# Window masks made in the first stage, first attention row loaded in the projections, landmark values in bursts of two chunks with the flips in the loop

## The edit

The masks (`hot` and `bad`) are made in the `load` stage, on VectorE and ScalarE, and `hot_rows` is stored there. In `qkv0`, `bad` goes into both slots of the k window at the start, and the first band of q and k is loaded once the first two groups are stored. To make room, the weights and the buffers `xn`, `v_sb` and `zeros` lie in the area of the residual. In `lmv` the product with v runs for two chunks at a time, with four buffers for the transposed chunk, and reads v in place without a staged copy; the flips are run in the heads of the second group, in banks of their own; the loop over groups is unrolled in full. The loads of the key and query parts write every third partition in place of 32 neighbouring ones.

```diff
 # load_and_group_stats
+                sp.dma_start(row_bad[:, :], ...).then_inc(bad_landed, 16)
+                sp.wait_ge(cleared, 1)
+                    for c in range(TC):
+                        sp.dma_start(col_bad[p0:p0 + QC, :, COL0[c]:COL0[c] + WC], ...).then_inc(bad_landed, 16)
...
+                act.wait_ge(bad_landed, 16 * (1 + TC))
+                nc.scalar.copy(k.bad[HOT0:, :, :], col_bad[HOT0:, :, :]).then_inc(cols_set, 1)
+                act.wait_ge(cols_set, 1)
+                nc.scalar.copy(k.bad[HOT0:HOT0 + QR, :, :], rows_of.to_broadcast([QR, WR, SIDE])).then_inc(bad_made, 1)
...
+                pool.wait_ge(hot_made, 1)
+                for i in range(TR):
+                    pool.dma_start(k.hot_rows[i].bitcast(F32), hot[HOT0:, kind, :, :, :]...).then_inc(hot_stored, 16)
...
+                pool.wait_ge(hot_stored, 16 * TR)
...
+                dve.wait_ge(const_landed, 16)
+                make_hot()
 # new helpers, used by qkv0 and na
+def load_window_part(k, eng, i, s, part, landed):
+    for of, parts, to, cols in ((k.q_parts, Q_PARTS, k.na_q, GRP), (k.k_parts, K_PARTS, k.na_k, WR * SIDE)):
+        eng.dma_start(to[part:P:PARTS + 1, s, :, :].bitcast(F32),
+                      of[parts[part], :, bass.ds(GRP * i, cols)].rearrange("(h d) n -> d h n", d=DH).bitcast(F32)).then_inc(landed, 16)
+def load_hot_rows(k, pool, i, s):
+    hot0 = PARTS * DH
+    pool.dma_start(k.na_q[PARTS:P:PARTS + 1, s, :, :].bitcast(F32),
+                   k.hot_rows[bass.ds(i, 1), :, :].rearrange("o p n -> p o n").bitcast(F32).to_broadcast([P - hot0, HEADS, GRP])
+                   ).then_inc(k.high_landed[s], 16)
 # neighbourhood_qkv
+        def first_row_stored(eng):
+            eng.wait_ge(pad_stored, 96)
+            eng.wait_ge(qk_stored[0], 64)
+            eng.wait_ge(qk_stored[1], 64)
...
+                first_row_stored(pool)
+                load_window_part(k, pool, 0, 0, 2, k.high_landed[0])
+                load_hot_rows(k, pool, 0, 0)
...
+                for s in range(2):
+                    sp.dma_start(k.na_k[PARTS:P:PARTS + 1, s, :, :].bitcast(F32), k.bad[...]...).then_inc(k.bad_set, 16)
                 for b, i in pairs(sp):
...
+                    if b == 0 and isinstance(i, int) and i == 0:
+                        first_row_stored(sp)
+                        for part in range(2):
+                            load_window_part(k, sp, 0, 0, part, k.qk_landed[0])
 # neighbourhood_attention: the same work leaves the start of the stage
-                sp.dma_start(row_bad[:, :], ...
-                load_qk(0, 0)
-                sp.wait_ge(bad_made, 1)
-                for s in range(2):
-                    sp.dma_start(k_w[PARTS:P:PARTS + 1, s, :, :].bitcast(F32), ...
-                pool.wait_ge(hot_made, 1)
-                load_high(0, 0)
-                make_hot()
 # load_key_parts, and the same in load_query_parts
-        pool.dma_start(k.k_w[part * DH:(part + 1) * DH, h, :],
+        pool.dma_start(k.k_w[part:PARTS * DH:PARTS, h, :],
 # landmark_values_and_conv
-        probs_t = sb("probs_t", [P, 2, GRP])
-        v_w = sb("v_w", [P, 2, TB, DH])
+        probs_t = sb("probs_t", [P, 4, GRP])
...
+        def buffer(h, c):
+            return (NS * h + c) % 4
         def groups(eng):
-            return turns(eng, NGR, 1, 1)
+            return range(NGR)
...
                 def values(n, h, c):
                     if c == 0:
-                        pe.wait_ge(v_staged, HC * n + h + 1)
                         wait(pe, b3_ready, HC * n + h - 1)
-                    wait_copied(pe, HC * n + h, c)
+                    if c % 2 == 0:
+                        wait_copied(pe, HC * n + h, c)
+                        wait_copied(pe, HC * n + h, c + 1)
                     for t in range(GT):
-                        last = nc.tensor.matmul(banks[...], v_w[:, h % 2, blk, :],
-                                                probs_t[:, c % 2, t * P:(t + 1) * P],
+                        last = nc.tensor.matmul(banks[...], k.v1[:, n, blk, h * DH:(h + 1) * DH],
+                                                probs_t[:, buffer(h, c), t * P:(t + 1) * P],
...
+                def flips(h):
+                    for f in (2 * h, 2 * h + 1):
+                        if f == 0:
+                            pe.wait_ge(toep_landed, 32)
+                        wait(pe, flipped, f - 1)
+                        nc.tensor.matmul(banks[:, W_BANK + f % 2, 0:TOEP], flip[:, :], toep[:, f, :],
+                                         start=True, stop=True).then_inc(flip_done, 1)
...
                             transpose(n, h, c)
-                            if c:
+                            if c in (2, 4):
+                                values(n, h, c - 2)
                                 values(n, h, c - 1)
-                            elif (x := before(n, h)):
+                            elif c == 0 and (x := before(n, h)):
+                                values(*x, NS - 2)
                                 values(*x, NS - 1)
...
+                        if n == 1:
+                            flips(h)
 # copies of both engines
-                    wait(dve, pv_done, m - 1)
+                    wait(dve, pv_done, m - 3)
 # scalar
-                            stage_values(*x)
+                        if n == 1:
+                            for f in (2 * h, 2 * h + 1):
+                                act.wait_ge(flip_done, f + 1)
+                                nc.scalar.copy(toep[:, f, :], banks[:, W_BANK + f % 2, 0:TOEP]).then_inc(flipped, 1)
```

More of the change, by code:

```diff
@@ L161, in load_and_group_stats @@
         group_avg = sb("group_avg", [P, P])
+        HOT0, MID = PARTS * DH, 2 * TC
+        hot = sb("hot", [P, 3, TC, QR, QC], F32R)
+        col_bad = sb("col_bad", [P, WR, SIDE], BF16)
+        row_bad = sb("row_bad", [QR, KEYS], BF16)
+        cleared, bad_landed, cols_set, bad_made = sem("cleared"), sem("bad_landed"), sem("cols_set"), sem("bad_made")
+        hot_made, hot_stored = sem("hot_made"), sem("hot_stored")
         const_landed, avg_landed = sem("const_landed"), sem("avg_landed")
@@ L180, in _ @@
                         sp.dma_start(k.wout0[:, :, :], k.w_out0.rearrange("(j p) n -> p j n", p=P)).then_inc(avg_landed, 16)
+                sp.dma_start(row_bad[:, :], bass.AP(k.mask_dram.tensor, (MID + 1) * QT * KEYS, [[QC * KEYS, QR], [1, KEYS]]).bitcast(BF16)
+                             ).then_inc(bad_landed, 16)
+                sp.wait_ge(cleared, 1)
+                with nc.allow_non_contiguous_dma(reason="rows of eighteen mask values, once"):
+                    for c in range(TC):
+                        p0 = HOT0 + QR + (c % 2) * QC
+                        sp.dma_start(col_bad[p0:p0 + QC, :, COL0[c]:COL0[c] + WC],
+                                     bass.AP(k.mask_dram.tensor, (MID + c) * QT * KEYS, [[KEYS, QC], [0, WR], [1, WC]]).bitcast(BF16)
+                                     ).then_inc(bad_landed, 16)
                 sp.dma_start(k.w_in[:, :, :], k.w_qkv1.rearrange("(i p) d -> p i d", p=P)).then_inc(k.w1_landed, 16)
@@ L216, in _ @@
                         last.then_inc(x_copied, 1)
+                act.wait_ge(bad_landed, 16 * (1 + TC))
+                nc.scalar.copy(k.bad[HOT0:, :, :], col_bad[HOT0:, :, :]).then_inc(cols_set, 1)
+                act.wait_ge(cols_set, 1)
+                rows_of = row_bad[:, :].rearrange("p (r c) -> p r c", c=WC)[:, :, 0:1]
+                nc.scalar.copy(k.bad[HOT0:HOT0 + QR, :, :], rows_of.to_broadcast([QR, WR, SIDE])).then_inc(bad_made, 1)
             @block.gpsimd
             def _(pool):
+                nc.gpsimd.memset(col_bad[HOT0:, :, :], 0.0).then_inc(cleared, 1)
+                pool.wait_ge(cleared, 1)
                 nc.gpsimd.memset(neg_half[:, :], -0.5).then_inc(half_ready, 1)
                 nc.gpsimd.memset(k.neg_half[:, :], -0.5).then_inc(half_ready, 1)
+                pool.wait_ge(hot_made, 1)
+                for i in range(TR):
+                    kind = 1 if i % (TR // B) == 0 else 2 if i % (TR // B) == TR // B - 1 else 0
+                    pool.dma_start(k.hot_rows[i].bitcast(F32), hot[HOT0:, kind, :, :, :].rearrange("p c r x -> p (c r x)").bitcast(F32)
+                                   ).then_inc(hot_stored, 16)
                 pool.wait_ge(half_ready, 2)
@@ L224, in _, with make_hot @@
                 nc.gpsimd.tensor_tensor(k.gn_scale[:, :], square[:, :], neg_half[:, :], ALU.pow).then_inc(rstd_ready, 1)
+                pool.wait_ge(hot_stored, 16 * TR)
             @block.vector
             def _(dve):
+                def make_hot():
+                    for par in range(2):
+                        of_col = k.ident[HOT0:, HOT0 + QR + par * QC:HOT0 + QR + (par + 1) * QC].unsqueeze(1)
+                        for kind, pieces in enumerate((((0, QR, None),), ((0, 3, 3), (3, QR, None)), ((0, 5, None), (5, QR, 4)))):
+                            for r0, r1, to in pieces:
```

(88 more changed lines are left out.)

8 lines of the change are left out of this document (1 added, 7 removed).

## What the kernel has to compute

```python
# layer 1: group norm, then 7x7 neighbourhood attention, 8 heads of 32
qkv = group_norm(x) @ w_qkv ; q = q / sqrt(32)
logits = einsum(q, k[7x7 clipped neighbourhood]) ; attn = softmax(logits)
x = x + (attn @ v[same neighbourhood]) @ w_out
# layer 2: Nystrom attention on the 2304 tokens of an image, 128 landmarks m of 18 tokens
q_l, k_l = landmark means of q and k
attn1 = softmax(q k_l^T) ; attn2 = softmax(q_l k_l^T) ; attn3 = softmax(q_l k^T)
out = attn1 @ pinv(attn2) @ (attn3 @ v)           # attn3 @ v: 16 pairs of image and head
out = out + conv33(v, w_res)                      # 33 taps along the tokens, per head
t = t + out @ w_out.T + b_out
# layer 3: mixture of 8 experts, 2 of them used, exact gelu
```

## Where the time went without the edit

| what | before |
|---|---|
| device time, median of 3 runs | 1510.83 us (1510.35 to 1511.84) |
| profiled execution, its own time / its span | 1513.73 us / 1512.2 us |
| TensorE matmuls busy, share of the span | 1357.2 us, 90% |
| VectorE busy | 995.8 us, 66% |
| ScalarE busy | 735.5 us, 49% |
| GpSimd busy | 368.1 us, 24% |
| mean granted TensorE clock | 0.944 |
| data moved by the DMA engines | 144.80 MB, mean 96 GB/s |

### One profiled run, no edit

The page is one execution under the profiler, slowest core; times in us unless marked ns, Lnnn a source line. Parts: engine busy times, 40 slices in busy tenths (PEclk is TensorE's granted clock), DMA queues, the critical chain, the costliest instruction groups (busy, mean ns, idle before and its releaser), DMA issues. The chain is left out here.

```text
span 1512.2 us, 31971 instructions
## 1 busy us (share of the span) xinstructions
PE 1357.2 (90%) x10316; PEld 1200.5 (79%) x10316; DVE 995.8 (66%) x2272; ACT 735.5 (49%) x1968; POOL 368.1 (24%) x522
## 2 busy tenths in 40 slices
PE   3991989999799769999999899997599999999998
PEld 3991767777589659965568799994399999999998
DVE  4551998999699664467731588885356656666654
ACT  3551877888556325556641466662233333333332
POOL 1002122222121165003100355552122213222210
PEclk7996899999989969999989999998799999999999
DMA  6688787878211046026600000000300100200000
GB/s 208 235 312 275 232 258 249 271 261 272 78 53 53 4 164 182 13 68 137 138 1 0 5 1 1 2 0 1 100 12 1 56 22 21 77 1 0 11 21 31
DMA packets 100544, 144.80 MB, mean 96 GB/s; under 512 B 15195, under 2 KB 86171, under 8 KB 98915
## 3 DMA queue, kind: packets, MB, share of 16 engines
q1 hardware_dynamic: 88546, 105.64, 21.2%
q0 software_dynamic: 11904, 37.97, 9.5%
HBM read 97.71 MB, written 44.48 MB: 94 GB/s over the span
## 5 line engine op out<-in xcount | busy, mean ns | idle before, releaser
L2146 ACT ACTIVATE moe_hid<-banks,moe_b 128x384 f32<-128x384 f32 x192 | 111.7, 582 | 268.2 <-PE banks L121 268.2
L2187 DVE CAST moe_hid_hi<-moe_hid 128x384 fp32r<-128x384 f32 x192 | 106.4, 554 | 150.2 <-ACT moe_hid L2146 148.8
L761 ACT ACTIVATE na_probs<-banks,na_neg_max 96x252 f32<-96x252 f32 x384 | 174.5, 461 | 56.4 <-DVE na_neg_max L697 52.9
L697 DVE TENSOR_REDUCE na_neg_max<-banks 96x2 f32<-96x504 f32 x192 | 125.5, 670 | 33.7 <-PE banks L608 33.7
L119 PE MATMUL banks<-moe_y_hi,moe_w_hi 128*128 128x384 f32 x384 | 132.2, 344 | 12.1 <-DVE moe_w_lo L2211 12.0
L2189 DVE TENSOR_TENSOR moe_hid_lo<-moe_hid,moe_hid_hi 128x384 fp32r<-128x384 f32 x192 | 129.4, 674 | 6.7
L119 PE MATMUL banks<-moe_hid_hi,moe_w_hi 128*128 128x384 f32 x384 | 130.2, 339 | 0.0
L120 PE MATMUL banks<-moe_y_lo,moe_w_hi 128*128 128x384 f32 x384 | 129.9, 338 | 0.0
L121 PE MATMUL banks<-moe_y_hi,moe_w_lo 128*128 128x384 f32 x384 | 129.8, 338 | 0.0
L121 PE MATMUL banks<-moe_hid_hi,moe_w_lo 128*128 128x384 f32 x384 | 129.1, 336 | 0.0
L120 PE MATMUL banks<-moe_hid_lo,moe_w_hi 128*128 128x384 f32 x384 | 129.0, 336 | 0.0
(11 more groups left out here) (299 smaller groups left out, 3412.5 us busy)
## 6 DMA issues: line engine op xcount, KB each, us to landing
na_k_w<-k_parts SPq DMA_DIRECT2D x24, 672.0 KB, 7.4
k_w<-k_parts POOLq DMA_DIRECT2D x48, 288.0 KB, 7.7
na_v_w<-v_pad SPq DMA_DIRECT2D x96, 126.0 KB
q_parts<-qkv_qk SPq DMA_DIRECT2D x24, 384.0 KB, 3.4
k_parts<-qkv_qk SPq DMA_DIRECT2D x24, 384.0 KB, 4.1
na_q_w<-q_parts SPq DMA_DIRECT2D x24, 384.0 KB, 6.3
moe_raw_w<-in_w SPq DMA_DIRECT2D x8, 1024.0 KB
na_k_w<-k_parts POOLq DMA_DIRECT2D x12, 672.0 KB, 6.4
```

What stands on the lines that cost most here:

```text
L697: nc.vector.tensor_reduce(neg_max[:, c, 2 * p:2 * p + 2], banks[0:QT, S_BANK + p, 0:2 * KEYS].rearrange("p (e m) -> p e m", e=2), axis=AX. ...
L761: nc.scalar.activation(probs[:, p % 2, e, :], banks[0:QT, S_BANK + p, e * KEYS:(e + 1) * KEYS], ACT.Exp, bias=neg_max[:, c, h:h + 1], accu ...
L2146: nc.scalar.activation(hid[:, m % RAW, :], banks[:, H_BANK + m % 2, 0:GRP], ACT.Gelu, bias=b1[:, n, m:m + 1]).then_inc(h_act, 1)
L2187: nc.vector.tensor_copy(hid_hi[:, m % RING, :], hid[:, m % RAW, :]).then_inc(hid_hi_ready, 1)
```

## On the chip

The kernel now needs 0.97% less time.

The kernel after took 1497.38 us (median of 4 runs, 1495.98 to 1502.63) against 1511.34 us before (median of 4 runs, one more than in the table above); the ratio is 0.9903, with a 95% interval of 0.9882 to 0.9924: faster by 14.7 us (11.5 to 17.8). The forecast was 1479 us, in a range of 1469 to 1491. The profiled execution is the slowest of the four: 1502.63 us, span 1501.1 us, 11.1 us under the span of before.

The account below looks back on a forecast made before the run. The prediction took TensorE to set the end at both changed places; 1510.8 - 25 (idle start) + 4 (projections and load stage) - 11 (landmark stage) = 1479 us, 1469 to 1491 in 8 of 10 cases.

Parts of the forecast that it names:

- The idle time at the start of the attention: Between last projection and first score product: TensorE's 32.4 us wait for masks and first band shrinks by 25 us.
- The cost in the projections, put at 3 us: In the projections, the moved q and k loads use spare DMA share but delay stores: 3 us lost.
- a store or two: In the projections, the 3.5 MB of q and k delay this many stores; 3 us lost there.
- The bursts of two chunks, 10 us: Landmark loop: bursts halve the turns to narrow value products, idle 0.17 us each; about 0.6 us a head, 10 in all.
- The loop as a whole, forecast 5 us shorter: Landmark loop: 10 us gained from halved turns, less about 5 us of TensorE time for flips moved in.
- 5 for the flips: Landmark loop: flips run inside it cost TensorE about 5 us at full clock.
- 8 us for the flips that leave it: After the landmark loop: flips cost 7.9 us there, taken as 8 us gained when they move into the loop.
- 2 us for the low clock: End of landmark stage: the convolution starts sooner, partly at the low clock, giving back some 2 us.
- a forecast of 11: Landmark stage: net gain 10 + 8 - 5 - 2 = 11 us from bursts and moved flips.

## Review

### Why the forecast of 1479 us was too low, and what the time was made of

The change made the kernel 14.7 us faster (11.5 to 17.8); the forecast was 32. The largest gain is idle time of TensorE between the last projection and the first score product of the neighbourhood attention, 32.4 us before and 6.6 after; the largest give-back is that the loads which made this possible hold up the stores of the projections, 6 us. Against the forecast's sum, running the value products of the landmark stage for two chunks at a time brought nothing in place of 10 us (unrolling the loop, which the sum did not have, made up for 3 of them), the projections lost 6 us in place of 3, and the first tile of the attention 4 us in place of none. Some 5 us more lie in the other tiles, and their cause is open.

**The idle time at the start of the attention: right.** The forecast took 25 us off it; 25.8 went. With the first band's q and k loaded late as before, and only the masks early, 23.0 us of it remained: the masks are worth 9.4 us and the band 16.4.

**The cost in the projections, put at 3 us: too low by half.** From the first cast to the last product they took 88.4 to 89.5 us in the three traces that have these loads in one burst, 82.6 to 82.9 in the three in which the first layer is as before, so 6.2 us more on the means. The forecast had seen spare DMA share, 0.80 busy, and the order of the queue ("a store or two"), but not that ScalarE would have to wait 8.8 us for one of these stores. TensorE stood still for 4.8 us, and then ran at half clock for 3.4 us, which costs half of that again: 4.8 + 1.7 = 6.5. With the same loads spread over the projections, the stage took 82.8 us at a DMA share of 1.00, and the kernel was 22.9 us faster than before in place of 14.7. With the band's loads out of the stage, the projections took 82.0.

**The first tile: missing from the sum.** It took 17.8 to 18.1 us from the first score to its sum with x, against 13.5 to 15.2. The loads of v and x are issued when the stage begins; in the old kernel they landed while TensorE stood idle for other loads, and now the first product with v waits 3.7 us for them. This is 3.8 us on the means.

**The bursts of two chunks, 10 us: wrong, the largest miss.** The forecast took every turn to the 32-column value products for 0.17 us of lost time, since TensorE's weight loads stood idle for so long ahead of them (13.3 us in the loop), and added the turns back, for which it had no row: half of 13.3 us over 16 heads is 0.4 us a head, and it took 0.6. This is the step that failed. That idle time belongs to the weight loads alone; the value products themselves were idle for 0.4 us in the same 112 us, so that nothing showed that the loop would be shorter without it. With single chunks put back into the changed kernel the loop took 102.91 us, with bursts 102.84, and the kernels' times were 0.9889 and 0.9903 of the old one's. The bursts brought the weight loads' idle time ahead of these products only from 16.2 us to 15.1, and the products then waited for 4.9 us in place of 0.0, 4.0 of it for VectorE's copies. TensorE's busy time fell from 110.4 to 102.7 us of 112, and the loop did not get shorter by it. Whether the turns were off the path, or a burst loses by waiting for two copies what it saves in turns, is open; that two flips more make a head 1.2 us longer speaks against much slack on TensorE. The Trainium skill, TensorEngine Tiling (Array Packing), section Key Properties, says that a change of tiling mode drains TensorE. The idle 0.17 us ahead of most runs of 32-column weights agrees with it, and with half as many changes the loop took as long.

**The loop as a whole, forecast 5 us shorter (10 less 5 for the flips): it came out even.** Unrolling its last rolled groups, which the forecast passed over, took a head from 7.07 to 6.60 us, and alone it made the kernel 4.4 us faster (1.7 to 7.1). The clue stood in the old trace: the heads of its unrolled last group took 6.6 us each, with single chunks. The flips took this back: a head with two of them takes 7.71 us for 6.55, 4.6 us in four heads, where 5 was forecast. In all the 15 steps from head to head took 102.3 us before and 102.8 after.

**The end of the landmark stage, 8 us for the flips that leave it less 2 us for the low clock: right.** From the copy of the pseudoinverse's products to the first convolution copy it is 9.9 us before and 2.9 after, so 7.0, with the convolution's first products at half clock inside. The whole stage gained 6.8 us in the trace; its part of the change alone gained 5.4 us in the timed runs (2 to 8.8), for a forecast of 11.

**The bands behind the first tile: not settled.** They took 251.1 us in the changed kernel's trace and 239.1 before, 12 us more with the same 2844 products. A window over exactly these tiles, before:

```profile
164.87:403.98 239.11, 222.88 (x2844) 172.52 (x2842) 221.25 (x505) 192.11 (x772) 63.83 (x123) 0.99 0.74 239
```

and after (length, then busy time of TensorE, its weight loads, VectorE, ScalarE and GpSimd, clock, DMA share, GB/s):

```profile
150.33:401.40 251.07, 231.59 (x2844) 178.92 (x2842) 221.69 (x506) 192.20 (x772) 63.91 (x123) 0.95 0.73 230
```

VectorE's and ScalarE's work is the same to half a microsecond; what differs is TensorE's clock, 0.99 and 0.95. The changed kernel was at half clock for 27.3 us of this stretch and the old one for 3.4, and 12.0 / 23.9 is 0.5 us for each us at half clock. The falls follow stalls at the start of a band; there are five of them, 44.4 us apart, behind a pair of stalls in every second band. From the timeline of the changed kernel, two bands:

```profile
198.33 0.49 PE L642 MATMUL banks<-na_k,na_q 128*96 128x252 f32 x2 [1.70 <-DMA na_k<-k_parts]
...
200.70 0.55 PE L667 MATMUL banks<-na_probs_t,na_v_w 126*32 126x96 f32 x8 [1.13 <-DVE na_probs_t L723]
...
242.13 0.50 PE L642 MATMUL banks<-na_k,na_q 128*96 128x252 f32 x2 [1.05 <-DMA na_k<-k_parts]
...
244.68 0.69 PE L667 MATMUL banks<-na_probs_t,na_v_w 126*32 126x96 f32 x9 [1.30 <-DMA na_x_w<-in_x]
```

and the windows in which the clock was down behind them (the figure behind GpSimd's busy time, 0.50, is the clock):

```profile
199.50:206.30 6.80, 5.67 (x49) 4.17 (x48) 3.48 (x9) 3.39 (x13) 1.29 (x3) 0.50 0.97 263
243.90:250.70 6.80, 6.02 (x51) 4.58 (x52) 3.34 (x8) 3.03 (x13) 1.35 (x3) 0.50 0.97 260
```

Across the seven other traces these tiles took 239 to 245 us with 3.4 to 13.7 us at half clock. The means are 246.0 us for the three traces that load the band in one burst (27.3, 10.2 and 6.8 us at half clock) and 241.0 for the three in which the first layer is as before; the kernel with the loads spread had 239.1. With such a difference of 5 us, and 1 us in the load stage, the sum of the stretches is 1.1 + 6.2 - 26.1 + 3.8 + 5.0 - 7 = -17, for a measured -14.7 (-11.5 to -17.8); without it, it is -22 and outside. But these are one execution each, of which one is extreme, and a kernel whose attention was left as it was took 4.3 us more than before in this stretch as well. Whether the change brings such falls more often, or whether they are chance, stays open. The Trainium skill, TensorE: Matmul & The Clock Gate, section HAM oscillation — how this bites in real kernels, describes a kernel whose waits for loads send the clock down again and again, and prices this at half of the time spent throttled. The two traces here agree with that price, at 0.5 us for each us; five others, each taken against the old kernel's, give 0.4 to 1.0.

### What to carry to other kernels

- A busy share near 1 on an engine does not make the small gaps of its weight loads worth anything: look for a stretch of the same loop that runs at another pace (here the unrolled last group) and ask what is different there, before you price a gap.
- When loads move out of an idle stretch, list what else used that stretch to land, and ask which buffer waits for the store that the moved loads will delay. Put them on the queue in pieces no longer than the slack of that buffer: here pieces in place of the burst, with the same bytes in the same stage, were worth 4 us in the traces up to the first tile's end, and 8 us in the timed runs.
- Count a stall of TensorE together with the stretch at half clock that follows it.

### What the runs showed of the hardware that was not expected

- With a DMA share of 1.00 and 338 GB/s beside the projections, TensorE was busy 77.0 of 77.0 us and the stage took 82.8 us, as without the added loads; ScalarE waited at most 2.5 us for a store. At 0.93 and 314 GB/s, with the loads in one burst, ScalarE waited 8.8 us for one and the stage lost 6 us.
- Two stalls of TensorE of 1.05 to 1.7 us, two microseconds apart, came just before the clock fell to 1.2 GHz for 6.8 us, in the middle of a busy stage; in the old kernel a like pair (1.06 and 1.22 us, at 209.8 and 212.1 us) had no such fall behind it.
- A rolled loop cost 0.47 us a head of 7 us on this kernel (7.07 against 6.60 us) with nothing else changed. Which instruction or wait in it costs this, no run shows.
